# Graph kernel on one Trainium2 core: totals of the first edge loop from bf16 one-hots and three-part weights

## The chip, the cores and the metric

The kernel runs on one core of one Trainium2 chip. The metric is the device time of the whole program in microseconds (us), as the median of repeated runs. Its engines are PE (TensorE, matrix multiplies, with PEld for its weight loads), DVE (VectorE), ACT (ScalarE), POOL (GpSimd) and SP (SyncE, which only issues DMAs here). The engines run side by side and meet at semaphores.

## What is computed

The model has two graph layers, each followed by a feed-forward layer. There are 12500 nodes with 256 features, and 212500 edges that are sorted by destination. Only the first graph layer matters here:

```
h = x @ Wv + bv
q = h @ wq + bq
k = h @ wk + bk
e = q[src] + k[dst]
c = jnp.where(e > 0, e, NEG_SLOPE * e)
m = jax.ops.segment_max(c, dst, num_segments=n)
ex = jnp.exp(c - m[dst])
s = jax.ops.segment_sum(ex, dst, num_segments=n)
attn = ex / s[dst]
msg = h[src] * attn[:, None]
out = jax.ops.segment_sum(msg, dst, num_segments=n)
```

So every destination gets a softmax over its incoming edges, and the weighted sum of the rows of h that these edges point at. NEG_SLOPE is 0.2.

## The kernel before

`build` runs the stages one after the other. `edges0` is the stage that the change touches. It walks the sorted edges in items of 256 edges (831 rows of edges, cut again where a tile of 128 destinations ends, which makes 928 items). GROUP = 4 items make a turn, so that there are GROUPS = 232 turns; each item has CH = 2 columns of 128 edges, so that a turn has COLS = 8 columns.

Every engine runs its own program over the turns, and semaphores tie them together:

- POOL (`gather`, L642 to 654) issues eight indirect DMAs a turn (L652), one for each column. Each fetches 128 rows of h with their q from `hq_d` into the ring `R`, which holds four turns. Before it fills a place of the ring it waits until the sums of four turns ago are done.
- SP (`load`) fetches the destinations of the edges, repeated on all partitions (`drow`), and the marks where segments begin (`seg`).
- PE's turn (`step`, L722) first makes `edge_values` of the next turn: eight small bf16 matmuls that pick k by destination (L683), and two transposes of q out of `R` (L689), which wait for the gather. Then come `totals` of this turn (L708, into `pL`), `turn_maxima` of the next turn (L696, into `pM`) and `sums` of this turn (L719, eight products of 128x128 by 128x256 in fp32, into `pA`). The name `e_pS` in rows is the bank that holds both k and q.
- ACT (`weights`) makes the weights w = exp(dd) (L744) and multiplies the one-hot matrices `OH` by them (L748), which gives `W` in fp32. `factors` (L757) and `rescale` (L765) bring the sums to the running maximum.
- DVE's turn (`step`, L896) runs `scans` of the next turn (L813 to 821: maxima forward and backward within segments), `maxima` of this turn (L846 to 870, a chain of small steps that reads `pL`), with `shifts` of the next turn (L830 to 839) filled into its gaps, then the one-hots of the turn after (L795, L802), and `merge` of the last turn (L877, and L888 four times, which adds to the accumulator `acc`).

The order within each engine is written out by hand: `fill` and `between` are called in the gaps of `maxima` and `merge`. `m_v` counts the small steps of DVE; each step that depends on the one before it waits for that count. `load_tiles` reads four tile numbers into DVE's registers in the first gap of `maxima`.

`totals` needs two numbers for each destination and item: the total weight, and the total of weight times stabiliser (the value `c[:, 1]` that was subtracted before the exponential). Both come from one fp32 product of `W` with two extra columns of `R`: ONECOL, which is set to 1 once (L781), and SCOL, into which DVE copies the stabilisers every turn (L838).

## Time and profile before

| | us |
|---|---|
| median of 3 runs | 6981.23 (6979.09 to 6981.49) |
| the profiled execution, its own time | 6980.19 |
| its span, first to last instruction | 6978.1 |
| mean granted clock of TensorE, share of full | 0.839 |
| edge loop of this stage, about | 230 to 2629 |

The span is cut into 40 slices of 174.5 us on the page; the stage fills slices 2 to 15. The page gives the busy time of each engine and the costliest groups of instructions. For a stage inside the span, the views that are restricted to a stretch are of more use: groups of instructions with the idle time ahead of them and who ended it, and the instructions in order of time. "Issue" as a releaser is time in which the engine waited for nothing that the profile shows.

### The profile page before, as it was taken

The page shows a single profiled execution, that of the slowest core. Times are in us where ns is not written, and L with a number is a line of the kernel's source. Part 1 is how long each engine was busy: PE and PEld are TensorE (multiplying, and loading weights), DVE is VectorE, ACT ScalarE, POOL GpSimd, SP SyncE. Part 2 cuts the span into 40 slices and gives each one's busy share as a digit, 9 for nine tenths or more (in the row PEclk, how much of TensorE's full clock was granted, in tenths as well). Part 3 has the DMA queues.
Part 4 walks back from the last instruction along what each step waited for, and adds up shares of the span by engine and source line. Part 5 has one row for each costly group of instructions (what it writes and reads, how often), then busy time and mean ns, then how long its engine had stood idle before and what let it go on. Part 6 is the DMA issues. An engine that isn't in the chain of part 4 may idle for free. (4 is left out here: it accounts for less than half of the span.)

```text
span 6978.1 us, 135595 instructions
## 1 busy us (share of the span) xinstructions
PE 5683.9 (81%) x27521; PEld 4651.4 (67%) x27523; DVE 4875.9 (70%) x15126; ACT 3629.8 (52%) x10138; POOL 4108.1 (59%) x4853
## 2 busy tenths in 40 slices
PE   7588889888898885799989777777777787776499
PEld 4477777767777670699965566666666666654398
DVE  5677777777777775333346788888888889888622
ACT  4344444444444443433321687888887887864133
POOL 4677777777777774100011677777777777754122
PEclk9677766777767765899999899999999999987699
DMA  5444444444444445211135888888888888865211
GB/s 147 114 129 130 129 129 128 129 129 128 129 129 129 129 120 191 81 54 54 54 111 186 267 289 285 285 287 288 287 287 287 286 288 285 287 214 188 74 54 47
DMA packets 628641, 1211.86 MB, mean 174 GB/s; under 512 B 107668, under 2 KB 334856, under 8 KB 628582
## 3 DMA queue, kind: packets, MB, share of 16 engines
q0 software_dynamic: 244608, 752.35, 35.2%
q1 hardware_dynamic: 299348, 343.26, 16.3%
q10 hardware_dynamic: 84626, 115.60, 4.8%
q8 instruction: 21, 0.34, 0.0%
q14 instruction: 38, 0.31, 0.0%
HBM read 1074.36 MB, written 136.43 MB: 174 GB/s over the span
## 5 line engine op out<-in xcount | busy, mean ns | idle before, releaser
L652 POOL DMA_INDIRECT e_R<-hq_d,e_idx x1856 | 1803.2, 972 | 558.1 <-issue 554.9
L1643 POOL DMA_INDIRECT h_R<-qv_d,h_idx x1856 | 1762.5, 950 | 555.6 <-issue 520.8
L1694 PE MATMUL h_pA<-h_R,h_OH 128*128 128x256 f32 x3712 | 1021.4, 437 | 499.5 <-ACT h_OH L1743 402.3
L719 PE MATMUL e_pA<-e_R,e_W 128*128 128x256 f32 x3712 | 1380.8, 552 | 0.0
L1694 PEld LDWEIGHTS h_pA<-h_R,h_OH 128*128 128x128 f32 x3712 | 797.8, 220 | 721.7 <-ACT h_OH L1743 396.4
L719 PEld LDWEIGHTS e_pA<-e_R,e_W 128*128 128x128 f32 x3712 | 1053.6, 291 | 238.0
L1679 PE MATMUL h_pK<-h_kt,h_OHT 128*128 128x256 f32 x3712 | 848.7, 381 | 25.2 <-DMA h_kt<-k_d 16.3
L1679 PEld LDWEIGHTS h_pK<-h_kt,h_OHT 128*128 128x128 f32 x3712 | 704.9, 191 | 131.4 <-DVE h_prod L1771 18.9
L757 ACT ACTIVATE e_ab<-e_dab 128x8 f32<-128x8 f32 x232 | 48.4, 209 | 1380.7 <-DVE e_dab L869 1380.7
L1743 ACT ACTIVATE h_OH<-h_OH,h_ssum,h_minus 128x128 f32<-128x128 f32 x1856 | 739.4, 480 | 7.8
L1771 DVE TENSOR_TENSOR h_prod<-h_pK,h_R 128x1024 f32<-128x1024 f32 x464 | 561.5, 1220 | 247.7 <-DMA h_R<-qv_d,h_idx 247.1
L748 ACT ACTIVATE e_W<-e_OH,e_w 128x128 f32<-128x128 bf16 x1856 | 567.3, 388 | 7.6
L1732 ACT ACTIVATE h_OH<-iota,h_dcol 128x128 f32<-128x128 f32 x1856 | 564.0, 386 | 0.1
L1777 DVE TENSOR_REDUCE h_sc<-h_prod 128x32 f32<-128x1024 f32 x464 | 541.8, 1209 | 0.0
L1784 DVE TENSOR_TENSOR h_R<-h_R,h_ex 128x1024 f32<-128x1024 f32 x464 | 535.6, 1196 | 1.3
L708 PEld LDWEIGHTS e_pL<-e_R,e_W 128*128 128x128 f32 x3712 | 499.6, 215 | 19.6
L708 PE MATMUL e_pL<-e_R,e_W 128*128 128x2 f32 x3712 | 507.4, 267 | 0.0
L1255 ACT ACTIVATE gh<-gpH,gb 128x128 f32<-128x128 f32 x784 | 245.6, 364 | 437.7 <-PE gpH L1210 437.7
L361 POOL TENSOR_TENSOR grs<-gve,half 128x1 f32<-128x1 f32 x98 | 53.9, 550 | 699.3 <-DVE gve L354 699.3
L888 DVE SCALAR_TENSOR_TENSOR acc<-acc,e_ab,e_tmp 128x257 f32 x928 | 454.7, 490 | 14.8 <-DVE acc L888 1.9
L802 DVE TENSOR_SCALAR e_OH<-iota_b,e_dcol 128x128 bf16<-128x128 bf16 x1856 | 402.2, 266 | 0.0
L1795 DVE TENSOR_TENSOR acc<-acc,h_pA 128x256 f32 x928 | 389.3, 420 | 16.0 <-PE h_pA L1694 4.0
(317 smaller groups left out, 8683.8 us busy)
## 6 DMA issues: line engine op xcount, KB each, us to landing
h_kt<-k_d SPq DMA_DIRECT2D x928, 128.0 KB
e_drow<-drow_d SPq DMA_DIRECT2D x232, 256.0 KB
h_drow<-drow_d SPq DMA_DIRECT2D x232, 256.0 KB, 5.9
e_R<-hq_d,e_idx POOLq DMA_INDIRECT x1856
h_R<-qv_d,h_idx POOLq DMA_INDIRECT x1856
x_d<-f_x ACTq DMA_DIRECT2D x98, 256.0 KB, 2.3
gxrow<-x_d SPq DMA_DIRECT2D x98, 256.0 KB, 2.6
qv_d<-p_qvk ACTq DMA_DIRECT2D x98, 256.0 KB, 2.1
```

Of the source, the lines that this page charges most:

```text
L652: g.indirect_dma_start(R[:, r, n // CH, n % CH, 0:D + 1], None, s.hq_d[:, :], bass.IndirectOffsetOnAxis(ap=idx[:, h, u % IRUN, n:n + 1], a ...
L708: last = pe.matmul(pL[:, n // CH, :], W[:, u % 2, n, :], R[:, u, n // CH, n % CH, ONECOL:HCOLS], start=n % CH == 0, stop=n % CH == CH - 1)
L719: last = pe.matmul(pA[:, u % 2, half, n % 2, :], W[:, u % 2, n * CH + j, :], R[:, u, n, j, 0:D], start=j == 0, stop=j == CH - 1)
L748: act.activation(W[:, u % 2, n, :], OH[:, u % 2, n, :], ACT.Copy, scale=w[:, u % 2, n:n + 1]).then_inc(m_W, 1)
L1643: g.indirect_dma_start(R[:, r, n // CH, n % CH, :], None, s.qv_d[:, :], bass.IndirectOffsetOnAxis(ap=idx[:, k, r, n:n + 1], axis=0)).then_ ...
L1679: last = pe.matmul(pK[:, n, j, :], OHT[:, u % 2, n, j * P:(j + 1) * P], kt[:, u % 2, n, :], start=True, stop=True)
L1694: last = pe.matmul(pA[:, n // 2, n % 2, :], OH[:, u % 2, n * CH + j, :], R[:, u % DEEP, n, j, D:], start=j == 0, stop=j == CH - 1)
L1732: last = act.activation(OH[:, u % 2, n, :], s.iota[:, :], ACT.Abs, bias=dcol[:, u % 2, n:n + 1], scale=-1.0)
L1743: last = act.activation(OH[:, u % 2, n, :], OH[:, u % 2, n, :], ACT.Relu, bias=ssum[:, n:n + 1], scale=minus[:, n:n + 1])
L1771: v.tensor_tensor(prod[:, n, :, :], pK[:, 2 * n:2 * n + 2, :, :].rearrange("p n c d -> p (n c) d"), R[:, u % DEEP, 2 * n:2 * n + 2, :, 0:D ...
L1777: return v.tensor_reduce(sc[:, n * 2 * CH:(n + 1) * 2 * CH, :], prod[:, n, :, :].rearrange("p c (h d) -> p (c h) d", d=HD), X, ALU.add)
L1784: v.tensor_tensor(rv, rv, ex[:, n * 2 * CH:(n + 1) * 2 * CH, :].unsqueeze(3) .to_broadcast([P, 2 * CH, HEADS, HD]), ALU.mult).then_inc(m_V, 1)
```

## The change

The two totals no longer come from `W`. PE multiplies the plain one-hots `OH` (bf16) with a bf16 matrix of six columns for each column of edges: weight and weight times stabiliser, each split into three bf16 parts whose sum is the fp32 number. DVE makes the parts in a new function `split`: one product w * c, then round, subtract, round, subtract, round. Parts 0 to 3 of these six steps stand in the four gaps of `merge`, parts 4 and 5 behind it. `pL` becomes four times two times three numbers wide, and a reduction at the head of `maxima` adds the three parts into `tot`. The extra columns of `R`, the memset, the wait of POOL for it, the copy of the stabilisers and the copy of `pL` are gone. `totals` waits for `m_parts` in place of `m_W`, and `sums` now waits for `m_W` itself. In `maxima` the steps keep their order, but move by one gap against `fill`, and the step that waits for `dab` gets one more link.

```diff
@@ -601,9 +601,11 @@
         z = sb("e_z", [P, 2, GROUP, CH])
         c = sb("e_c", [P, 2, GROUP, CH])
         dd = sb("e_dd", [P, COLS])
-        w = sb("e_w", [P, 2, COLS])
+        w = sb("e_w", [P, 2, 2, COLS])
+        rest = sb("e_rest", [P, 2, 2, COLS])
+        parts = sb("e_parts", [P, COLS, 2, KPARTS], BF16)
         rl = sb("e_rl", [P, GROUP])
-        ltmp = sb("e_ltmp", [P, 2, GROUP])
+        tot = sb("e_tot", [P, 2, GROUP, 2])
         none = sb("e_none", [P, GROUP])
         sn = sb("e_sn", [P, GROUP])
         run = sb("e_run", [P, GROUP + 1])
...
@@ -698,15 +700,15 @@
                     last.then_inc(m_mxe, 1)
 
                 def totals(i, u):
+
                     b = RING * i + u
+                    pe.wait_ge(m_parts, b + 1)
+                    if before(i, u, RING):
+
+                        pe.wait_ge(m_dab, b)
                     for n in range(COLS):
-
-                        pe.wait_ge(m_W, COLS * b + n + 1)
-                        if n == 0 and before(i, u, RING):
-
-                            pe.wait_ge(m_dab, b)
-                        last = pe.matmul(pL[:, n // CH, :], W[:, u % 2, n, :], R[:, u, n // CH, n % CH, ONECOL:HCOLS],
-                                         start=n % CH == 0, stop=n % CH == CH - 1)
+                        last = pe.matmul(pL[:, n // CH, :, :], OH[:, u % 2, n, :], parts[:, n, :, :], start=n % CH == 0,
+                                         stop=n % CH == CH - 1)
                     last.then_inc(m_l, 1)
 
                 def sums(i, u, half):
...
@@ -715,6 +717,7 @@
 
                         pe.wait_ge(m_tmp, (b - 2) * GROUP + 2 * half + 2)
                     for n in (2 * half, 2 * half + 1):
+                        pe.wait_ge(m_W, COLS * b + (n + 1) * CH)
                         for j in range(CH):
                             last = pe.matmul(pA[:, u % 2, half, n % 2, :], W[:, u % 2, n * CH + j, :],
                                              R[:, u, n, j, 0:D], start=j == 0, stop=j == CH - 1)
...
@@ -741,11 +744,11 @@
                     if not first(i) or u >= 2:
 
                         act.wait_ge(m_sum, 2 * (b - 1))
-                    act.activation(w[:, u % 2, :], dd[:, :], ACT.Exp).then_inc(m_w, 1)
+                    act.activation(w[:, u % 2, 0, :], dd[:, :], ACT.Exp).then_inc(m_w, 1)
                     act.wait_ge(m_w, b + 1)
                     act.wait_ge(m_oh, b + 1)
                     for n in range(COLS):
-                        act.activation(W[:, u % 2, n, :], OH[:, u % 2, n, :], ACT.Copy, scale=w[:, u % 2, n:n + 1]
+                        act.activation(W[:, u % 2, n, :], OH[:, u % 2, n, :], ACT.Copy, scale=w[:, u % 2, 0, n:n + 1]
                                        ).then_inc(m_W, 1)
 
                 def factors(i, u):
...
@@ -835,7 +837,6 @@
                                                ).then_inc(m_z, 1)
                     else:
                         v.wait_ge(m_z, 2 * b + 2)
-                        v.tensor_copy(R[:, u, :, :, SCOL], c[:, 1, :, :])
                         v.tensor_tensor(dd[:, :], c[:, 0, :, :], c[:, 1, :, :], ALU.subtract).then_inc(m_dd, 1)
 
                 def maxima(i, u, base, fill):
...
@@ -843,38 +844,59 @@
 
                     b = RING * i + u
                     v.wait_ge(m_l, b + 1)
-                    v.tensor_scalar(rl[:, :], pL[:, :, 0], 1e-30, None, ALU.max).then_inc(m_v, 1)
-
-                    v.tensor_scalar(none[:, :], pL[:, :, 0], 0.5, -BIG, ALU.is_lt, ALU.mult)
+                    v.tensor_reduce(tot[:, u % 2, :, :], pL[:, :, :, :], X, ALU.add).then_inc(m_v, 1)
                     fill(0)
                     v.wait_ge(m_v, base + 1)
-                    v.reciprocal(rl[:, :], rl[:, :]).then_inc(m_v, 1)
+                    v.tensor_scalar(rl[:, :], tot[:, u % 2, :, 0], 1e-30, None, ALU.max).then_inc(m_v, 1)
+
+                    v.tensor_scalar(none[:, :], tot[:, u % 2, :, 0], 0.5, -BIG, ALU.is_lt, ALU.mult)
                     fill(1)
                     v.wait_ge(m_v, base + 2)
-                    v.tensor_tensor(sn[:, :], pL[:, :, 1], rl[:, :], ALU.mult).then_inc(m_v, 1)
+                    v.reciprocal(rl[:, :], rl[:, :]).then_inc(m_v, 1)
                     fill(2)
                     v.wait_ge(m_v, base + 3)
-                    v.tensor_tensor(sn[:, :], sn[:, :], none[:, :], ALU.add).then_inc(m_v, 1)
+                    v.tensor_tensor(sn[:, :], tot[:, u % 2, :, 1], rl[:, :], ALU.mult).then_inc(m_v, 1)
                     fill(3)
                     v.wait_ge(m_v, base + 4)
+                    v.tensor_tensor(sn[:, :], sn[:, :], none[:, :], ALU.add).then_inc(m_v, 1)
+                    v.wait_ge(m_v, base + 5)
                     v.tensor_tensor_scan(run[:, 1:GROUP + 1], s.fresh[:, ds(b * GROUP, GROUP)], sn[:, :],
                                          run[:, 0:1], ALU.add, ALU.max).then_inc(m_v, 1)
-                    v.tensor_copy(ltmp[:, u % 2, :], pL[:, :, 0])
-                    v.wait_ge(m_v, base + 5)
+                    fill(4)
+                    v.wait_ge(m_v, base + 6)
                     v.tensor_tensor(old[:, :], run[:, 0:GROUP], s.fresh[:, ds(b * GROUP, GROUP)], ALU.add
                                     ).then_inc(m_v, 1)
-                    fill(4)
-                    v.wait_ge(m_v, base + 6)
+                    v.wait_ge(m_v, base + 7)
                     v.tensor_tensor(dab[:, 0, :], old[:, :], run[:, 1:GROUP + 1], ALU.subtract)
                     v.tensor_tensor(dab[:, 1, :], sn[:, :], run[:, 1:GROUP + 1], ALU.subtract).then_inc(m_dab, 1)
                     v.tensor_copy(run[:, 0:1], run[:, GROUP:GROUP + 1]).then_inc(m_v, 1)
 
+                def split(i, u, part):
+
+                    b = RING * i + u
+                    base = LINKS_P * b
+                    if part == 0:
+                        v.wait_ge(m_w, b + 1)
+                        v.tensor_tensor(w[:, u % 2, 1, :], w[:, u % 2, 0, :], c[:, 1, :, :].rearrange("p n c -> p (n c)"),
+                                        ALU.mult).then_inc(m_split, 1)
+                        return
+                    v.wait_ge(m_split, base + part)
+                    old = w[:, u % 2, :, :] if part < 3 else rest[:, 0, :, :]
+                    k = (part - 1) // 2 if part < 5 else KPARTS - 1
+                    bf = parts[:, :, :, k].rearrange("p c w -> p w c")
+                    if part == 5:
+                        v.tensor_copy(bf, rest[:, 1, :, :]).then_inc(m_parts, 1)
+                    elif part % 2:
+                        v.tensor_copy(bf, old).then_inc(m_split, 1)
+                    else:
+                        v.tensor_tensor(rest[:, k, :, :], old, bf, ALU.subtract).then_inc(m_split, 1)
+
                 def merge(i, u, base, tiles, between=None):
 
                     b = RING * i + u
                     h = u % 2
                     v.wait_ge(m_ab, b + 1)
-                    v.tensor_tensor(tmp[:, h, :, D], ltmp[:, h, :], ab[:, h, 1, :], ALU.mult).then_inc(m_v, 1)
+                    v.tensor_tensor(tmp[:, h, :, D], tot[:, h, :, 0], ab[:, h, 1, :], ALU.mult).then_inc(m_v, 1)
                     for n in range(GROUP):
                         if between:
                             between(n)
...
@@ -920,9 +942,16 @@
                         def between(n):
                             if ahead:
                                 select_columns(*ahead, (COLS - GROUP + n,))
+                            if following:
+                                split(*following, n)
                         merge(*past, base, tiles, between)
                     else:
                         select_columns(*ahead, range(COLS - GROUP, COLS))
+                        for part in range(GROUP):
+                            split(*following, part)
+                    if following:
+                        for part in range(GROUP, LINKS_P + 1):
+                            split(*following, part)
 
                 for u in (0, 1):
                     copy_destinations(0, u)
...
@@ -931,6 +960,8 @@
                 scans(0, 0, 0)
                 for part in range(3):
                     shifts(0, 0, LINKS_S, part)
+                for part in range(LINKS_P + 1):
+                    split(0, 0, part)
                 turns(v, GROUPS, RING, step, peel_last=True)
                 merge(*LAST_TURN, (GROUPS - 1) * LINKS + LINKS_S + LINKS_M, load_tiles(nc, s, ENGINE.DVE, GROUPS - 1))
 
```

How the change moves the instructions, at three places. `ISA` is a register instruction of an engine's own sequencer; a row with xN stands for N alike.

PE, from the transposes of the next turn to the sums of this one, before:

```order
L689 MATMUL e_pS<-ident,e_R 4x128 [waits e_g3]
L689 MATMUL e_pS<-ident,e_R 4x128
L708 MATMUL e_pL<-e_R,e_W 128x2 [waits e_dab,e_W]
L708 MATMUL e_pL<-e_R,e_W 128x2 [waits e_W] x7
L696 MATMUL e_pM<-ident,e_mx 128x4 [waits e_mx]
L696 MATMUL e_pM<-ident,e_mx 128x4
L719 MATMUL e_pA<-e_R,e_W 128x256 [waits e_tmp]
L719 MATMUL e_pA<-e_R,e_W 128x256 x3
```

and with the change:

```order
L691 MATMUL e_pS<-ident,e_R 4x128 [waits e_g3]
L691 MATMUL e_pS<-ident,e_R 4x128
L710 MATMUL e_pL<-e_parts,e_OH 128x6 [waits e_dab,e_parts]
L710 MATMUL e_pL<-e_parts,e_OH 128x6 x7
L698 MATMUL e_pM<-ident,e_mx 128x4 [waits e_mx]
L698 MATMUL e_pM<-ident,e_mx 128x4
L722 MATMUL e_pA<-e_R,e_W 128x256 [waits e_W,e_tmp]
L722 MATMUL e_pA<-e_R,e_W 128x256
```

The eight fp32 products with `W` have become eight bf16 products with `OH`; they wait for the parts, and no longer for `W`, whose wait is now ahead of the sums.

DVE, the last step of `merge` and the head of the next turn's `scans`, before:

```order
L802 TENSOR_SCALAR e_OH<-iota_b,e_dcol 128x128 [waits e_old]
L888 ISA [waits e_v,e_tmp]
L888 SCALAR_TENSOR_TENSOR acc<-acc,e_ab,e_tmp 128x257
L813 SCALAR_TENSOR_TENSOR e_fwd<-e_seg,e_pS 4x256 [waits e_q]
L814 SCALAR_TENSOR_TENSOR e_bwd<-e_seg,e_pS 4x256
```

and with the change:

```order
L804 TENSOR_SCALAR e_OH<-iota_b,e_dcol 128x128 [waits e_old]
L890 CAST e_parts<-e_rest 128x2x8 [waits e_split]
L910 ISA [waits e_v,e_tmp]
L910 SCALAR_TENSOR_TENSOR acc<-acc,e_ab,e_tmp 128x257
L892 TENSOR_TENSOR e_rest<-e_rest,e_parts 128x16 [waits e_split]
L888 CAST e_parts<-e_rest 128x2x8 [waits e_split]
L815 SCALAR_TENSOR_TENSOR e_fwd<-e_seg,e_pS 4x256 [waits e_q]
```

One step of `split` stands ahead of each addition to `acc`, and the last two (a subtraction and a cast) stand behind the last addition, ahead of the scans.

DVE, the chain of small steps that reads the totals (`maxima`, with `shifts` in its gaps), before:

```order
L846 TENSOR_SCALAR e_rl<-e_pL 128x4 [waits e_l]
L848 TENSOR_SCALAR e_none<-e_pL 128x4
L141 TENSOR_LOAD tile_i
L141 ISA x8
L830 TENSOR_TENSOR e_z<-e_pM,e_kS 128x8 [waits e_v,e_mxe]
L851 RECIPROCAL e_rl<-e_rl 128x4 [waits e_v]
L834 SCALAR_TENSOR_TENSOR e_c<-e_z 128x16 [waits e_z]
L854 TENSOR_TENSOR e_sn<-e_pL,e_rl 128x4 [waits e_v]
L838 COPY e_R<-e_c 128x8 [waits e_z]
L839 TENSOR_TENSOR e_dd<-e_c 128x8
L857 TENSOR_TENSOR e_sn<-e_sn,e_none 128x4 [waits e_v]
L784 CAST e_dcol<-dst_t 128x8
```

and with the change:

```order
L847 TENSOR_REDUCE e_tot<-e_pL 128x8 [waits e_l]
L141 TENSOR_LOAD tile_i
L141 ISA x8
L832 TENSOR_TENSOR e_z<-e_pM,e_kS 128x8 [waits e_v,e_mxe]
L850 TENSOR_SCALAR e_rl<-e_tot 128x4 [waits e_v]
L852 TENSOR_SCALAR e_none<-e_tot 128x4
L836 SCALAR_TENSOR_TENSOR e_c<-e_z 128x16 [waits e_z]
L855 RECIPROCAL e_rl<-e_rl 128x4 [waits e_v]
L840 TENSOR_TENSOR e_dd<-e_c 128x8 [waits e_z]
L858 TENSOR_TENSOR e_sn<-e_tot,e_rl 128x4 [waits e_v]
L786 CAST e_dcol<-dst_t 128x8
L861 TENSOR_TENSOR e_sn<-e_sn,e_none 128x4 [waits e_v]
```

A reduction has come in ahead of the load of the tile numbers (L141), the first two steps of the chain have moved behind it, and the copy of the stabilisers into `R` is gone.

## Rows read from the trace of the kernel before

**Rows 1.** Page: busy time of each engine over the span.
```profile
PE 5683.9 (81%) x27521; PEld 4651.4 (67%) x27523; DVE 4875.9 (70%) x15126; ACT 3629.8 (52%) x10138; POOL 4108.1 (59%) x4853
```

**Rows 2.** Busy time by stretch: us, busy (count) per engine, granted clock, DMA share, GB/s.
```profile
230.00:2625.00 2395.00, 2043.08 (x10208) 1720.39 (x10208) 1705.85 (x8117) 988.78 (x3248) 1816.52 (x1915) 0.72 0.46 128
```

**Rows 3.** Groups of instructions, 260 to 2600 us: count, busy, mean ns, idle before, releasers.
```profile
L652 POOL DMA_INDIRECT e_R<-hq_d,e_idx x1830 | 1778.5, 972 | 549.6 <-issue 547.2 <-POOL e_idx L636 1.5 <-PE e_pA L719 0.9
...
L719 PE MATMUL e_pA<-e_R,e_W 128*128 128x256 f32 x3660 | 1362.9, 552 | 0.0
...
L708 PE MATMUL e_pL<-e_R,e_W 128*128 128x2 f32 x3664 | 499.4, 267 | 0.0
...
L888 DVE SCALAR_TENSOR_TENSOR acc<-acc,e_ab,e_tmp 128x257 f32 x912 | 446.8, 490 | 12.1 <-issue 0.3
...
L813 DVE TENSOR_TENSOR_SCAN e_fwd<-e_seg,e_pS 4x256 f32<-4x256 f32 x229 | 154.5, 674 | 229.6 <-PE e_pS L689 229.6
...
L689 PE MATMUL e_pS<-ident,e_R 128*4 128x128 f32 x458 | 89.0, 277 | 312.4 <-DMA e_R<-hq_d,e_idx 312.4
...
L683 PE MATMUL e_pS<-k,e_OHT 128*128 x1832 | 81.9, 165 | 0.0
...
L838 DVE COPY e_R<-e_c 128x8 f32<-128x8 f32 x228 | 44.2, 194 | 0.0
...
L846 DVE TENSOR_SCALAR e_rl<-e_pL 128x4 f32<-128x4 f32 x229 | 37.0, 162 | 56.5 <-PE e_pL L708 52.7
...
L816 DVE TENSOR_REDUCE e_kS<-e_pS 128x8 f32<-128x24 f32 x229 | 33.2, 145 | 0.0
```

**Rows 4.** Line 652 in the same stretch: shortest, median and longest duration in ns.
```profile
L652 POOL DMA_INDIRECT e_R<-hq_d,e_idx x1830: 942/949/1239, 259.4 to 2599.5; - x183
```

**Rows 5.** Page: the second edge loop's gather.
```profile
L1643 POOL DMA_INDIRECT h_R<-qv_d,h_idx x1856 | 1762.5, 950 | 555.6 <-issue 520.8
```

**Rows 6.** Order of time, a turn at the higher clock: start us, us, engine, line, idle before.
```profile
1512.33 1.90 PE L708 MATMUL e_pL<-e_R,e_W 128*128 128x2 f32 x16
...
1512.53 0.68 DVE L813 TENSOR_TENSOR_SCAN e_fwd<-e_seg,e_pS 4x256 f32<-4x256 f32 x1 [0.27 <-PE e_pS L689]
...
1514.27 0.16 DVE L846 TENSOR_SCALAR e_rl<-e_pL 128x4 f32<-128x4 f32 x1
...
1515.97 0.17 DVE L830 TENSOR_TENSOR e_z<-e_pM,e_kS 128x8 f32<-128x8 f32 x1 [1.48 <-issue]
...
1519.15 0.49 DVE L888 SCALAR_TENSOR_TENSOR acc<-acc,e_ab,e_tmp 128x257 f32 x1
...
1519.29 1.17 POOL L652 DMA_INDIRECT e_R<-hq_d,e_idx  x1 [0.30 <-issue]
```

**Rows 7.** Order of time, a turn at the lower clock.
```profile
1502.31 2.71 PE L708 MATMUL e_pL<-e_R,e_W 128*128 128x2 f32 x16
...
1505.06 0.16 DVE L846 TENSOR_SCALAR e_rl<-e_pL 128x4 f32<-128x4 f32 x1 [0.77 <-PE e_pL L708]
...
1505.26 6.06 PE L719 MATMUL e_pA<-e_R,e_W 128*128 128x256 f32 x16
...
1510.52 0.49 DVE L888 SCALAR_TENSOR_TENSOR acc<-acc,e_ab,e_tmp 128x257 f32 x1
...
1510.53 0.94 POOL L652 DMA_INDIRECT e_R<-hq_d,e_idx  x1 [0.30 <-issue]
```

**Rows 8.** Order of time, a scan of four columns just ahead of a gather.
```profile
1168.54 0.29 DVE L860 TENSOR_TENSOR_SCAN e_run<-fresh,e_run,e_sn 128x4 f32<-128x4 f32 x1
...
1168.63 1.02 POOL L652 DMA_INDIRECT e_R<-hq_d,e_idx  x1 [0.30 <-issue]
```

**Rows 9.** Order of time, the end of the loop.
```profile
2608.21 0.38 PE L689 MATMUL e_pS<-ident,e_R 128*4 128x128 f32 x2 [1.69 <-DMA e_R<-hq_d,e_idx]
...
2619.09 0.16 DVE L846 TENSOR_SCALAR e_rl<-e_pL 128x4 f32<-128x4 f32 x1 [1.86 <-PE e_pL L708]
...
2628.73 0.49 DVE L888 SCALAR_TENSOR_TENSOR acc<-acc,e_ab,e_tmp 128x257 f32 x1 [0.21 <-DVE acc L888]
```

17 lines of the change are left out of this document (8 added, 9 removed).

## The prediction, made before the changed kernel ran

> **What bounds the kernel now.** I read the views in this order. The page's busy times come first, and they invite the wrong answer: PE is the busiest engine with 81% of the span, DVE has 70%, and POOL only 59% [rows 1]. The change takes work from PE and gives some to DVE, so one has to look at the stage itself. From 230 to 2625 us PE is busy for 2043 us of 2395, DVE for 1706 and POOL for 1817, and TensorE's granted clock is 0.72 of full, a mixture of its two levels of 1.2 and 2.4 GHz [rows 2]. Busy shares still don't tell who waits for whom. That is told by the idle columns of the groups [rows 3]. The gathers (L652) are busy for 1778.5 us of the 2340 us between 260 and 2600 and idle for 549.6; of the idle time 547.2 is "issue", waiting for nothing that the profile shows, and only 0.9 is a wait for PE. Together that is 2328 us, 99.5% of the stretch. POOL does nothing else: a gather takes 0.972 us and 0.300 us pass before the next, eight of them make 10.18 us a turn, and 232 turns make 2361 us. The other engines wait for it: PE sits 312.4 us ahead of the transposes (L689) until the gathered rows are there, 1.36 us a turn over 229 turns, and DVE sits 229.6 us ahead of its scans (L813), 1.00 us a turn, until those transposes are done [rows 3]. So the loop goes at the pace at which POOL makes gathers, and PE's 81% is work that is done inside that pace.
>
> **PE's part.** Removed are the 16 fp32 passes of L708 a turn: 499.4 us over 229 turns, 2.18 us each. Added are eight bf16 products. The nearest row is L683, eight bf16 products a turn with 0.165 us each [rows 3]; laid end to end they are 1.32 us, and they overlap in part, so PE gets back 0.9 us a turn or more. Where would it go? Behind the totals stands `turn_maxima`, which waits for DVE's scans. In a turn at the higher clock the totals start at 1512.33 and take 1.90, to 1514.23, and DVE, which began its scans at 1512.53, asks for the totals at 1514.27 without a wait [rows 6]. In a turn at the lower clock they take 2.71, and DVE waits 0.77 us for them [rows 7]. Over all turns this wait is 56.5 us, 0.25 a turn [rows 3]. It should go: 1.32 us are shorter than the 1.7 us that DVE's scans take. What is late next is the gathered rows, as before; the time gained becomes a longer wait for them. On the path: 0 us.
>
> **The new wait of PE for the parts.** Behind it are queued the totals, `turn_maxima` and the sums. The parts are done at the end of DVE's turn, ahead of its scans, and `turn_maxima` needs the end of those scans anyway, 1.7 us later. So the wait for the parts ends first, also where DVE is late. The wait for `W` has moved to the sums, and is over before them: the totals waited for it before without idle time (0.0 ahead of L708). 0 us.
>
> **DVE's part.** Added are six steps of `split` and a reduction, removed are two copies. The steps are of 8 or 16 numbers a partition. The copy L838, of 8 numbers, takes 0.194 us, the longest such row, and the reduction L816 0.145 [rows 3]. I bound the cost from above by adding full durations: 6 x 0.194 + 0.145 - 0.194 (L838) - 0.145 (the copy of `pL`, taken at the shortest row) = 0.97 us a turn. Such steps overlap partly where they don't depend on each other, and a dependent pair costs a little more, so I keep 0.97 as the upper bound and take 0.75. The wait of `split` for w is no new one: ACT makes w directly behind `ab`, which `merge` has waited for already, and behind that wait only the additions to `acc` are queued. The cover is DVE's idle time: 1.00 us a turn ahead of the scans, and the 0.25 us of waiting for the totals, together 1.25 us. 0.97 fits into it, with at least 0.28 left. On the path: 0 us. Each 0.1 us a turn beyond the cover would cost 23 us.
>
> **Collisions of DVE with the gathers.** This is the one term that can reach POOL. The median gather takes 0.949 us, the longest 1.239, and the mean is 0.972 [rows 3, 4]: 0.023 us on 1856 gathers is 43 us of the program. The second edge loop has a mean of 0.950 with the same operation [rows 5], so the 43 us belong to what runs beside the gathers here. In order of time one sees what: an addition to `acc` (L888) starts at 1519.15, a gather starts 0.14 later and takes 1.17 [rows 6]; where the gather starts only 0.01 behind such an addition it takes 0.94 [rows 7]. So a gather that starts inside the first third of a microsecond of a long DVE step is held up. That is a matter of phase, and the change shifts phases: the totals no longer make DVE late now and then, and the additions to `acc` move by some hundredths. From both sides: with no such collision the program gains 43 us; with one a turn at the full 0.29 it loses 232 x (0.29 - 0.184), 25 us, and with two a turn 92 us. What would chance give? There are five long steps a turn (four L888, one L795), each closed for 0.29 us, in a rhythm of 1.27 us, with a mean loss of half of 0.29: 5 x 0.29 x 0.145 / 1.27 = 0.166 us a turn. The trace has 8 x 0.023 = 0.184. So the present phases are neither lucky nor unlucky, and I take 0 for the shift, with about 20 us to either side.
>
> The six short steps add chances of their own. A scan of four numbers just ahead of a gather made it 1.02 us long, 0.07 over the median [rows 8]. Six such windows of 0.07 us cost 6 x 0.07 x 0.035 / 1.27 = 0.012 us a turn, 3 us in all. I take 3. The Trainium skill ("SBUF — State Buffer", section "Who interferes with whom") says that a DVE instruction with two SBUF inputs contends with a GpSimd instruction that reads SBUF, and one in a 2-port mode with any, and that the loser is blocked for the whole instruction; the trace agrees on who is held, but a hold of 0.29 us beside an addition of 0.49 is shorter than the whole instruction.
>
> **Start and end of the loop.** The first gather is ahead of one wait less, which I take at nothing. Behind the last gather there is a tail from 2608.21 to 2629.22, in which PE and DVE do set the pace. There DVE waits 1.86 us for the totals of the last turn [rows 9], because they wait for all of `W`. The parts are ready sooner, but the steps of `split` stand ahead. Between 0 and -1.9 us, I take -1.
>
> **Sum.** 6980.2 (the profiled execution's own time) + 0 (PE) + 0 (DVE) + 0 (shift of phases) + 3 (short steps) - 1 (tail) = 6982.2. The median of the runs is 1.0 above that execution, so 6983. A measurement of this kernel can tell about 0.2%, 14 us, from no change.
>
> **Rivals.** (a) PE is relieved and the loop gets faster. For it speaks PE's 81%. It would be 232 x 0.86 us, 200 us, and give 6780. Against it stands that POOL waits 0.9 us in all for PE: 0.03.
>
> (b) Phases get lucky. DVE's turn is tied to the landing of the gathered rows, so a phase, once good, can stay good in all turns. Between 14 and 43 us faster, 6955 for the middle: 0.19.
>
> (c) Phases get unlucky, one or two hits in each turn: 14 to 60 us slower, 7010: 0.18.
>
> (d) Each of the six short steps holds a gather for its whole duration. With 0.194 us each that is 6 x 0.194 x 0.097 / 1.27 = 0.089 us a turn, 21 us, instead of my 3, and gives 7001: 0.05. The Trainium skill's rule on shared access, named above, would have it so.
>
> (e) DVE's turn outgrows POOL's. It decides from 1.25 us a turn on; at 1.45 us it costs 46 us and gives 7026. For it: the parts end with two dependent steps, and the chain has one link more. Against it: my bound from full durations is 0.97. Another way to the same end is the clock: with less work PE may stay at its lower level in all turns. From the start of the totals to the end of the sums PE takes 9.0 us there, 1502.31 to 1511.32 [rows 7]; less the 0.77 that DVE waited, and with 1.32 at most for the k values and 0.38 for the transposes [rows 9], that is 9.9 us, still below 10.18. The Trainium skill ("TensorE: Matmul & The Clock Gate", section "HAM oscillation — how this bites in real kernels") says that idle gaps of PE bring the lower clock back, which speaks for that half of this rival. Together 0.07.
>
> **How the numbers follow.** My forecast (gathers set the pace, collisions as now, 6983 with 6969 to 6997) has 0.48. Faster by over 0.2%: (a) and (b), 0.22. Slower: (c), (d), (e), 0.30. The range of 6950 to 7020 leaves out (a), the outer quarter of (b), the outer third of (c) and half of (e), 0.17 together.
>
> **What would show it.** L652's group should again fill over 99% of its stretch, with a wait for PE near 0, and its mean against its median gives the collisions directly. The idle time ahead of L813 should fall from 1.00 to about 0.5 us a turn, that ahead of the reduction of `pL` to near 0, and PE's ahead of the transposes should grow. DVE's scans without any idle time ahead would prove (e); a gather that waits for PE would prove that the loop is bound elsewhere, and me wrong.

## The result, and the profile after

| | before | after |
|---|---|---|
| median of five runs, same chip, us | 6979.09 (6977.78 to 6981.49) | 6943.59 (6941.73 to 6946.43) |
| span of the profiled execution, us | 6978.1 | 6942.0 |
| mean granted clock, share of full | 0.839 | 0.852 |

The changed kernel is faster: ratio 0.9948 with a 95% interval of 0.9934 to 0.9963, 35.5 us. The forecast was 6983 with a range from 6950 to 7020, so the time lies 6 us below the range.

The page of the changed kernel: busy time of each engine, the queue that carries instructions (packets, MB, share), and the gathers of the two edge loops (count, busy, mean ns, idle before):

```profile
PE 5182.7 (75%) x25665; PEld 4146.7 (60%) x25667; DVE 4931.3 (71%) x16285; ACT 3629.7 (52%) x10138; POOL 4067.2 (59%) x4853
...
q14 instruction: 314, 2.57, 0.1%
...
L655 POOL DMA_INDIRECT e_R<-hq_d,e_idx x1856 | 1768.1, 953 | 557.9 <-issue 543.6
L1674 POOL DMA_INDIRECT h_R<-qv_d,h_idx x1856 | 1756.7, 946 | 555.0 <-issue 524.1
```

PE lost 501 us of work against [rows 1]. That is fourteen times the gain, so it can't be read off as the cause. The first gather row answers to the L652 row of the page before, which was this:

```profile
L652 POOL DMA_INDIRECT e_R<-hq_d,e_idx x1856 | 1803.2, 972 | 558.1 <-issue 554.9
```

The idle time is the same, and the gathers themselves are 35.1 us shorter, 972 to 953 ns each. The span fell by 36.1 us. So the gain is in how long a gather takes, not in a wait.

Groups of instructions of the changed kernel, 260 to 2560 us (the loop ends 33 us sooner, so the stretch is a little shorter than in [rows 3]):

```profile
L655 POOL DMA_INDIRECT e_R<-hq_d,e_idx x1826 | 1739.3, 953 | 548.4 <-issue 535.0 <-PE e_pA L722 13.4
...
L815 DVE TENSOR_TENSOR_SCAN e_fwd<-e_seg,e_pS 4x256 f32<-4x256 f32 x228 | 153.0, 671 | 201.9 <-issue 174.6 <-PE e_pS L691 27.2
...
L691 PE MATMUL e_pS<-ident,e_R 128*4 128x128 f32 x456 | 87.9, 275 | 251.6 <-DMA e_R<-hq_d,e_idx 251.6
...
L710 PE MATMUL e_pL<-e_parts,e_OH 128*128 128x6 bf16 x1824 | 80.0, 166 | 74.9 <-DVE e_parts L888 74.8
...
L698 PE MATMUL e_pM<-ident,e_mx 4*128 4x4 f32 x458 | 69.6, 220 | 470.3 <-DVE e_mx L821 470.3
...
L847 DVE TENSOR_REDUCE e_tot<-e_pL 128x8 f32<-128x24 f32 x229 | 38.6, 169 | 0.1
```

Busy and idle time of the gathers together are 2287.7 us of 2300, 99.5%, as before: POOL still sets the pace. PE's totals take 0.35 us a turn in place of 2.18, and what PE gained it now waits for, 2.05 us a turn for the maxima that DVE's scans make (L698, which was L696 and waited 14.2 us in all before; its row stands below). DVE's wait for the totals is gone (0.1 ahead of L847). One row is new in kind: ahead of its scans (L815) DVE stands idle for 174.6 us for which nothing in the profile is responsible ("issue"); that was a wait for PE before [rows 3]. In order of time it is one stop in every fourth turn. The row of L696 in the kernel before, 260 to 2600 us:

```profile
L696 PE MATMUL e_pM<-ident,e_mx 4*128 4x4 f32 x458 | 79.2, 241 | 14.2 <-DVE e_mx L819 4.9
```

DVE's scans and additions of the changed kernel, and beside them POOL's gathers (two excerpts, start us, us, engine, line, idle before):

```profile
1505.18 0.49 DVE L910 SCALAR_TENSOR_TENSOR acc<-acc,e_ab,e_tmp 128x257 f32 x1
1505.82 0.48 DVE L910 SCALAR_TENSOR_TENSOR acc<-acc,e_ab,e_tmp 128x257 f32 x1
1506.46 0.48 DVE L910 SCALAR_TENSOR_TENSOR acc<-acc,e_ab,e_tmp 128x257 f32 x1
1507.10 0.48 DVE L910 SCALAR_TENSOR_TENSOR acc<-acc,e_ab,e_tmp 128x257 f32 x1
1511.09 0.68 DVE L815 TENSOR_TENSOR_SCAN e_fwd<-e_seg,e_pS 4x256 f32<-4x256 f32 x1 [3.18 <-issue]
...
1520.26 0.67 DVE L815 TENSOR_TENSOR_SCAN e_fwd<-e_seg,e_pS 4x256 f32<-4x256 f32 x1
```
```profile
1505.55 0.95 POOL L655 DMA_INDIRECT e_R<-hq_d,e_idx  x1 [0.30 <-issue]
1506.81 0.96 POOL L655 DMA_INDIRECT e_R<-hq_d,e_idx  x1 [0.30 <-issue]
```

Two things are to be seen. DVE stops for 3.18 us ahead of one scan. The next turn begins 9.17 us later without any idle time: between two stops DVE runs faster than POOL, whose turn is 10.03 us, and makes up for it. And the gathers start 0.37 and 0.35 us behind an addition, and take 0.95 and 0.96. In [rows 6] one started 0.14 behind and took 1.17.

Over the stretch from 300 to 2400 us I paired the start of each gather with the start of the long DVE step ahead of it. In the kernel before, by the time between the two starts (to 0.01 us):

| gather starts behind the addition by, us | it takes, us |
|---|---|
| 0 to 0.06 | 0.95 |
| 0.10 | 1.22 |
| 0.12 | 1.20 |
| 0.16 | 1.15 |
| 0.20 | 1.11 |
| 0.24 | 1.07 |
| 0.28 | 1.02 |
| 0.36 and more | 0.95 to 0.96 |

A gather that starts between 0.1 and 0.3 us behind an addition ends about 1.31 us behind the addition's start, whenever it started. That is as if something of it were held off until about 0.36 us behind the addition's start (1.31 less 0.95); what is held inside the gather no row shows. Before, 145 gathers of that stretch took 1.0 us or more behind an addition and lost 31.1 us in all. After, it is 12 gathers and 1.3 us.

A held gather also saves the next one. In the turn of [rows 6], two additions and one gather further on:

```profile
1520.41 0.49 DVE L888 SCALAR_TENSOR_TENSOR acc<-acc,e_ab,e_tmp 128x257 f32 x1
```
```profile
1520.77 0.95 POOL L652 DMA_INDIRECT e_R<-hq_d,e_idx  x1 [0.30 <-issue]
```

The gather before it ended 0.22 us late, so this one starts 0.36 us behind its addition, past the window. Of the 145 held gathers 120 have a next gather that is two additions further on; it starts 0.35 us behind on average, and 6 of them are held. Of 207 turns 133 have one such hold, 6 have two and 68 none. So the additions hardly ever cost more than one hold a turn, and the kernel before has it in two turns of three.

So the question for the runs is whether this, and not PE's relief, is the cause, and what moved the phase.

### The profile page after: what moved, and what is told of

Read it like the earlier page. It is cut to its first block and busy times, and to the rows that moved or that the text cites. A ratio compares the mean times of both kernels' runs of the same rounds, so it can differ in the third digit from the quotient of the medians.

```text
span 6942.0 us, 133502 instructions
## 1 busy us (share of the span) xinstructions
PE 5182.7 (75%) x25665; PEld 4146.7 (60%) x25667; DVE 4931.3 (71%) x16285; ACT 3629.7 (52%) x10138; POOL 4067.2 (59%) x4853
## 3 DMA queue, kind: packets, MB, share of 16 engines
q0 software_dynamic: 244608, 752.35, 35.5%
## 5 line engine op out<-in xcount | busy, mean ns | idle before, releaser
L655 POOL DMA_INDIRECT e_R<-hq_d,e_idx x1856 | 1768.1, 953 | 557.9 <-issue 543.6
L1674 POOL DMA_INDIRECT h_R<-qv_d,h_idx x1856 | 1756.7, 946 | 555.0 <-issue 524.1
L1725 PE MATMUL h_pA<-h_R,h_OH 128*128 128x256 f32 x3712 | 1036.1, 441 | 481.1 <-ACT h_OH L1774 391.7
L722 PE MATMUL e_pA<-e_R,e_W 128*128 128x256 f32 x3712 | 1279.3, 519 | 0.0
L722 PEld LDWEIGHTS e_pA<-e_R,e_W 128*128 128x128 f32 x3712 | 980.7, 271 | 214.9
L804 DVE TENSOR_SCALAR e_OH<-iota_b,e_dcol 128x128 bf16<-128x128 bf16 x1856 | 440.4, 273 | 2.0
L698 PE MATMUL e_pM<-ident,e_mx 4*128 4x4 f32 x464 | 70.5, 220 | 475.6 <-DVE e_mx L821 475.6
L1241 PEld LDWEIGHTS gpH<-gxT,gw 128*128 128x128 f32 x3136 | 367.7, 193 | 7.8 <-ACT gxT L1276 2.8
```

The lines of the kernel that those rows point to most:

```text
L655: g.indirect_dma_start(R[:, r, n // CH, n % CH, :], None, s.hq_d[:, :], bass.IndirectOffsetOnAxis(ap=idx[:, h, u % IRUN, n:n + 1], axis=0) ...
L722: last = pe.matmul(pA[:, u % 2, half, n % 2, :], W[:, u % 2, n * CH + j, :], R[:, u, n, j, 0:D], start=j == 0, stop=j == CH - 1)
L1241: last = pe.matmul(pH[n // 2][:, n % 2, :], f.w1[:, k, n * P:(n + 1) * P], xT[:, u % 2, k, :], start=k == 0, stop=k == KD - 1)
L1674: g.indirect_dma_start(R[:, r, n // CH, n % CH, :], None, s.qv_d[:, :], bass.IndirectOffsetOnAxis(ap=idx[:, k, r, n:n + 1], axis=0)).then_ ...
L1725: last = pe.matmul(pA[:, n // 2, n % 2, :], OH[:, u % 2, n * CH + j, :], R[:, u % DEEP, n, j, D:], start=j == 0, stop=j == CH - 1)
```

## The experiments

Four explanations stand against each other. H: gathers are held up by long DVE steps, and the change moved the additions out of the gathers' starts. P: PE's relief shortens the loop. C: it is DVE's new stop, which loosens DVE from the landing of the rows. N: the split alone, by its place between the additions, spreads them. Times are medians, with the ratio to the kernel before, run in turn with them on the same chip (its medians there: 6979.67 for the first four, 6982.09 for the next four, 6975.7 for three, 6966.9 for the last). A table with the holds of all of them stands behind the last one.

**The split alone.** The kernel before, with the six steps of `split` on DVE, whose parts nobody reads.

```diff
                             if ahead:
                                 select_columns(*ahead, (COLS - GROUP + n,))
+                            if following:
+                                split(*following, n)
```

> The kernel before with the six steps of the split on DVE added at the places where the change puts them; nobody reads their result, and the totals are made from W as before. Theory H (hold-ups): the loop's time is that of POOL's gathers, and the change gained because the new DVE timeline keeps its long steps away from the starts of gathers. The loop of DVE is now as long in code as with the change, so it should also stand still once in four turns for about 3 us, and the gathers' mean should move away from 0.972, towards the 0.953 of the change; the time then follows as 1856 x (mean - 0.972). With the mean at 0.953 it is about 6945. Theory P (PE's relief made the gain): 6980 or a little above, since PE has all its work back.

Measured: 6978.52 us (6973.67 to 6986.11), ratio 0.9999 [0.9990, 1.0009]. Page and groups of this kernel:

```profile
q14 instruction: 314, 2.57, 0.1%
...
L655 POOL DMA_INDIRECT e_R<-hq_d,e_idx x1856 | 1802.5, 971 | 557.9 <-issue 548.0
```

No gain, and gathers of 971 ns, though the stop is there with its 314 packets. N and C fall as causes of their own. What I had expected under H, a mean that moves away from 0.972, did not come; the time is the one that I had put down for P. Taken alone, this run speaks for P.

**PE's part alone.** The changed kernel, where `split` runs for the first turn only; the totals use the parts of the first turn in all turns, so the split of the other turns is left out.

```diff
-                            if following:
-                                split(*following, n)
...
-                    pe.wait_ge(m_parts, b + 1)
+                    pe.wait_ge(m_parts, 1)
+                    pe.wait_ge(m_w, b + 1)
```

> The changed kernel with the parts made only once, ahead of the loop, so that the totals of all later turns are made from stale parts (left out: the split of all turns but the first). PE's relief alone, and DVE without the six steps and without their code. Theory P: at least the full gain, 6944 or less. Theory H: PE's relief gives nothing by itself; what the time is depends on the phases of DVE alone. DVE is locked to the landing of the rows in every turn, as before, and without the waits for the totals its additions to acc start some 6.5 us behind its scans, in the reach of a gather's start: mean of the gathers 0.965 to 0.985, time 6970 to 7005.

Measured: 6968.96 us (6966.32 to 6972.58), ratio 0.9986 [0.9976, 0.9995]. Groups of this kernel:

```profile
L655 POOL DMA_INDIRECT e_R<-hq_d,e_idx x1856 | 1788.1, 963 | 558.1 <-issue 542.5 <-PE e_pA L723 10.3 <-POOL e_idx L639 5.2
...
L816 DVE TENSOR_TENSOR_SCAN e_fwd<-e_seg,e_pS 4x256 f32<-4x256 f32 x232 | 156.5, 675 | 339.7 <-PE e_pS L691 339.7
```

All of PE's relief, with the changed chain of small steps on DVE, brings about 10 us (3 to 17 by the interval), a third of the gain, and again in the length of the gathers. It is well short of what P asks for, and just below the ranges that I had put down for H, in time (6970) and in mean (965). 0 and 10 don't add up to 35: the parts of the change don't act as costs that can be summed.

**The products of the totals four times.** The changed kernel with each of the eight products done four times over, 32 a turn.

```diff
-                    for n in range(COLS):
+                    for n in [m for _ in range(4) for m in range(COLS)]:
```

> The changed kernel with the eight products of the totals made four times over, the last time counting: PE gets 24 products a turn more, about as much time as the old fp32 totals took. Theory P: most of the gain is lost, 6970 to 6980. Theory H: PE has idle time at that place (it waits 470 us in all for the scans), so nothing moves unless DVE is made late; 6944 within 8.

Measured: 6943.42 us (6943.33 to 6946.72), ratio 0.9950 [0.9934, 0.9967], the same as the changed kernel. Groups of this kernel:

```profile
L655 POOL DMA_INDIRECT e_R<-hq_d,e_idx x1856 | 1769.1, 953 | 558.1 <-issue 547.4 <-PE e_pA L722 9.8 <-POOL e_idx L639 1.0
...
L710 PE MATMUL e_pL<-e_parts,e_OH 128*128 128x6 bf16 x7424 | 222.4, 166 | 73.7 <-DVE e_parts L888 73.6
...
L698 PE MATMUL e_pM<-ident,e_mx 4*128 4x4 f32 x464 | 70.6, 220 | 332.8 <-DVE e_mx L821 332.8
```

PE works 141 us more, and its wait for the maxima gets shorter by as much (475.6 to 332.8 over the whole program). That is a third of PE's relief in this group (507.4 us before, 81.5 after), not nearly all of it as I had expected of the edit. The rest would fit into the 332.8 us too, but that was not run. For the part that was given back P is refuted: it doesn't reach the time. The next run refutes P without PE's relief at all.

**The kernel before with a delay of DVE.** A memset of 256 numbers a partition at the head of `merge`, which writes a tile that nobody reads; nothing of the change is in it.

```diff
                     v.wait_ge(m_ab, b + 1)
+                    v.memset(pad[:, :], 0.0)
```

> The kernel before with one idle DVE step ahead of merge in every turn (a memset of 256 columns, about 0.2 us), so that the four additions to acc come later by that much. Theory H: the phases of all turns move, and the mean of the gathers with them, in one or the other direction by 0.01 or more, 20 us or more in the time, though no work was taken away; the time follows 6980 + 1856 x (mean - 0.972). Theory P: no change, 6980 within 5, or slightly slower.

Measured: 6951.65 us (6948.29 to 6954.68), ratio 0.9959 [0.9945, 0.9974]. Groups, and two pairs in order of time:

```profile
L653 POOL DMA_INDIRECT e_R<-hq_d,e_idx x1856 | 1772.7, 955 | 558.0 <-issue 546.1 <-PE e_pA L720 6.6 <-POOL e_idx L637 5.4
...
L877 DVE MEMSET e_pad<- 128x256 f32 x232 | 63.1, 272 | 1.1 <-issue 1.1
```
```profile
1506.57 0.48 DVE L890 SCALAR_TENSOR_TENSOR acc<-acc,e_ab,e_tmp 128x257 f32 x1
...
1507.83 0.48 DVE L890 SCALAR_TENSOR_TENSOR acc<-acc,e_ab,e_tmp 128x257 f32 x1
```
```profile
1506.60 0.95 POOL L653 DMA_INDIRECT e_R<-hq_d,e_idx  x1 [0.30 <-issue]
1507.85 0.95 POOL L653 DMA_INDIRECT e_R<-hq_d,e_idx  x1 [0.30 <-issue]
```

This is the clearest run of the study. DVE gets 63 us of useless work, nothing gets lighter, and the kernel is 28 us faster. The gathers now start 0.03 and 0.02 behind additions, on the near side of the window. The rows also show why one can hit or miss so wholly: every second addition falls 1.26 us behind the one before it (1506.57 and 1507.83), and gathers follow each other at 1.25. So the offset of one gather to its addition is that of the next one too, as long as the first is not held.

**Further delays.** The same memset in the changed kernel, and one of 512 numbers in both. The edit is the one above.

> The changed kernel with one idle DVE step (a memset of 256 columns, about 0.2 us) ahead of merge in every turn. Theory H: the phases that the change happened to land in are left again; the mean of the gathers rises from 0.953 to 0.96 or more, and the time with it, 6942 + 1856 x (mean - 0.953): 6955 to 6985. PE does the same work as with the change. Rival P: the gain stays, 6944 within 5.

Measured: 6968.5 us (6965.67 to 6972.15), ratio 0.9983 [0.9973, 0.9992], gathers of 965 ns, as H had it.

> The kernel before with a memset of 512 columns (about 0.5 us) ahead of merge. DVE's own turn grows from 8.9 to 9.4 us, still under the 10.05 that eight gathers take without hold-ups. Theory H: the time follows the mean of the gathers alone, 6978 + 1856 x (mean - 0.972), somewhere between 6935 and 7010, and POOL never waits for PE. Rival (DVE is the bound from some 9 us a turn on): 0.5 us x 232 slower, 7090.

Measured: 6970.98 us (6961.49 to 6979.96), ratio 0.9986 [0.9977, 0.9996], gathers of 964 ns in the profiled execution, which is the fastest of the ten.

> The changed kernel with the same memset of 512 columns. Theory S: the change has spent most of DVE's cover, because DVE now also stands still for 3.1 us once in four turns while code is loaded; four turns take DVE 39.3 us of the 40.2 that POOL needs, and with 4 x 0.4 us more DVE is the bound by some 0.7 us in four turns: 6944 + 58 x 0.7, about 6985, with waits of POOL for PE that the profile shows (over 30 us). Rival: the stand-still is covered whatever is added, and only the mean of the gathers decides (POOL waits for PE under 15 us).

Measured: 7004.54 us (6995.33 to 7007.5), ratio 1.0036 [1.0022, 1.0050]. Groups of the last one:

```profile
L656 POOL DMA_INDIRECT e_R<-hq_d,e_idx x1856 | 1784.5, 961 | 593.9 <-issue 556.5 <-PE e_pA L723 36.6 <-POOL e_idx L640 0.8
...
L816 DVE TENSOR_TENSOR_SCAN e_fwd<-e_seg,e_pS 4x256 f32<-4x256 f32 x232 | 155.4, 670 | 195.4 <-issue 176.5 <-PE e_pS L692 18.9
```

A delay that gains 28 us in the kernel before takes back most of the gain in the changed one, and twice that delay does less good in the kernel before. That is what a phase does. The changed kernel with 512 numbers shows a second limit: POOL is idle for 36 us more, and it is now PE's sums, behind DVE, that it waits for. The wait is what I had expected (over 30 us), the time is 20 us above my 6985. The kernel before took the same 0.485 us a turn without one microsecond more of idle time (557.8). So the changed kernel has spent most of DVE's cover.

**Second input of the additions from PSUM.** The kernel before, where the additions take their second input from a constant tile in PSUM. The sums of the turn are thereby not added to `acc`; all else is done, with the same duration of an addition.

```diff
-                        v.scalar_tensor_tensor(a, a, ab[:, h, 0, n:n + 1], tmp[:, h, n:n + 1, :], ALU.mult,
+                        v.scalar_tensor_tensor(a, a, ab[:, h, 0, n:n + 1], pZ[:, :, :], ALU.mult,
```

> The kernel before, where the four additions to acc take their second input from a fixed PSUM tile of ones in place of e_tmp (left out: the sums are not added to acc). The additions keep their place and nearly their length, but have one SBUF tensor as input in place of two. Theory R (a gather's start is held by a DVE step that reads two SBUF tensors): the hold-ups of 1.04 to 1.24 us beside additions go, the mean falls to 0.955 or below, and the time to 6945 or below. Rival (any long DVE step with SBUF input or output holds it): mean 0.965 to 0.98, 6965 to 6990.

Measured: 6947.49 us (6945.43 to 6954.15), ratio 0.9957 [0.9940, 0.9973]. Two pairs in order of time:

```profile
1503.90 0.48 DVE L892 SCALAR_TENSOR_TENSOR acc<-acc,e_ab,e_pZ 128x257 f32 x1
...
1505.15 0.48 DVE L892 SCALAR_TENSOR_TENSOR acc<-acc,e_ab,e_pZ 128x257 f32 x1
```
```profile
1504.04 0.95 POOL L654 DMA_INDIRECT e_R<-hq_d,e_idx  x1 [0.31 <-issue]
1505.30 0.95 POOL L654 DMA_INDIRECT e_R<-hq_d,e_idx  x1 [0.30 <-issue]
```

The gathers' mean is 955 ns (1772.7 us in all), as expected for the theory of two inputs in SBUF; the time is 2.5 us above the 6945 that I had put down. The gathers start 0.14 and 0.15 behind an addition, inside the window, and take 0.95, where [rows 6] had 1.17 at the same 0.14. The additions are as long as before. H has its mechanism: it is the second input in SBUF that holds the gather. The Trainium skill ("SBUF — State Buffer", section "Who interferes with whom") says that a DVE instruction with two SBUF inputs contends with a GpSimd instruction that reads SBUF and one with a single SBUF input, outside the 2-port modes, doesn't; for the additions the trace agrees, by these pairs. It also says that the loser is blocked for the whole instruction; here the hold is over about 0.36 us behind the start of a step of 0.49.

**The same as a complete kernel.** ACT rescales the sums in place in PSUM, DVE's additions read them there, and the column with the total is added by a step of its own, whose inputs are both in SBUF. Nothing is left out. Two waits change with it: PE's sums wait until DVE's additions of two turns ago are done, and DVE's additions wait for ACT in pairs.

```diff
-                        act.activation(tmp[:, u % 2, n, 0:D], pA[:, u % 2, n // 2, n % 2, :], ACT.Copy,
+                        act.activation(pA[:, u % 2, n // 2, n % 2, :], pA[:, u % 2, n // 2, n % 2, :], ACT.Copy,
...
-                        v.scalar_tensor_tensor(a, a, ab[:, h, 0, n:n + 1], tmp[:, h, n:n + 1, :], ALU.mult,
+                        v.scalar_tensor_tensor(a[:, :, D:D + 1], a[:, :, D:D + 1], ab[:, h, 0, n:n + 1], tmp[:, h, n:n + 1, D:D + 1], ALU.mult,
+                                               ALU.add)
+                        v.scalar_tensor_tensor(a[:, :, 0:D], a[:, :, 0:D], ab[:, h, 0, n:n + 1], pA[:, h, n // 2, n % 2:n % 2 + 1, :], ALU.mult,
```

> The kernel before, with ScalarE rescaling the sums in place in PSUM, so that VectorE's additions take their second input from PSUM (the column with the total is added by a small step of its own). Nothing is left out. VectorE gets four steps of about 0.1 us more per turn, 0.4 to 0.5 us, which lie in its cover of 1.25 us, if the longer loop body brings no stand-still. Theory of the hold-ups: the gathers that start 0.08 to 0.28 us behind an addition are no longer held, mean at most 0.955 us, 6940 to 6950 us in all. Rival that TensorE's relief matters: TensorE's work is as before, so no gain, about 6980. Rival that VectorE has no room: idle time of GpSimd ahead of the gathers that VectorE or TensorE ends, and about 7000.

Measured: 6949.2 us (6943.94 to 6949.91), ratio 0.9959 [0.9945, 0.9972]. Groups of this kernel, then two long steps of DVE and the gathers behind them:

```profile
L652 POOL DMA_INDIRECT e_R<-hq_d,e_idx x1856 | 1777.8, 958 | 557.7 <-issue 545.1 <-PE e_pA L719 11.6 <-POOL e_idx L636 1.0
```
```profile
593.53 0.49 DVE L795 TENSOR_SCALAR e_OHT<-e_drow,part 128x1024 bf16<-128x1024 bf16 x1
...
1528.32 0.47 DVE L890 SCALAR_TENSOR_TENSOR acc<-acc,e_ab,e_pA 128x256 f32 x1
```
```profile
593.72 1.11 POOL L652 DMA_INDIRECT e_R<-hq_d,e_idx  x1 [0.30 <-issue]
...
1528.41 0.94 POOL L652 DMA_INDIRECT e_R<-hq_d,e_idx  x1 [0.30 <-issue]
```

A gather 0.09 behind an addition takes 0.94, where it took about 1.2 before, and of the 80 gathers between 300 and 2400 us that started 0.1 to 0.3 us behind an addition none took more than 0.95. But the mean is 958, 3 ns above the bound that I had set. The first pair shows what is left: the row one-hots (L795), a single bf16 input of 1024 numbers, hold a gather in the same way (0.19 behind, 1.11), and their phase is now a worse one. The same section of the Trainium skill's page "SBUF — State Buffer" names such a step too, one in a 2-port mode, as one that contends; these rows agree, if that is the mode L795 runs in, which no row shows.

> The kernel of b_psum_acc with the 256 element memset at the head of VectorE's turn, 0.27 us per turn. If only the place of the additions in time decides, and the PSUM input does nothing, the time moves again by ten microseconds or more. If the PSUM input takes the holds away wherever the additions fall, it stands within 7 us of b_psum_acc, as long as VectorE's turn stays under GpSimd's 10.07 us.

Measured: 6964.86 us (6955.52 to 6973.1), ratio 0.9983 [0.9974, 0.9992]. Groups of this kernel:

```profile
L653 POOL DMA_INDIRECT e_R<-hq_d,e_idx x1856 | 1768.8, 953 | 577.9 <-issue 552.1 <-PE e_pA L720 25.0 <-POOL e_idx L637 0.8
```

The expectation of at most 7 us of difference was missed, but not by holds: the gathers are 9 us shorter still, and no addition holds one. POOL's idle time went up by 20 us, 13 of it a wait for PE's sums. The condition that I had attached, that DVE stays under POOL's turn, wasn't met: ahead of its scans DVE waits 17.1 us for PE's transposes, where it was 229.6 in the kernel before [rows 3].

> The changed kernel with the same edit, to see whether the two gains add up. It has only 4 holds left to take away in the stretch that was read, so no more than 1 us is to be had from them. VectorE is busy or standing still for 39.3 us of GpSimd's 40.2 us per four turns, and the small steps bring 1.6 to 2 us: VectorE becomes the bound, with the gathers waiting on TensorE's first product, 6980 to 7030 us. If VectorE's stand-still were not a cost, it would stay near 6943.

Measured: 7052.42 us (7049.81 to 7053.65), ratio 1.011 [1.0095, 1.0126]. Groups of this kernel:

```profile
L655 POOL DMA_INDIRECT e_R<-hq_d,e_idx x1856 | 1770.9, 954 | 660.6 <-issue 545.8 <-PE e_pA L722 114.0 <-POOL e_idx L639 0.8
```

The two gains don't add up. There was nothing left to win on the holds, and the wait for PE's sums, behind DVE, went from 13.4 to 114.0 us. The time is even 22 us above what I had put as the end. DVE, ahead of its scans, waits only 18.4 us for PE's transposes. So a DVE that was 70% busy before is the bound here, with four more steps a turn that take 0.22 us each as they stand and not the 0.1 that I had put. How much of it comes from the new wait of PE's sums for DVE's additions wasn't taken apart.

**Longer code, without the change.** The kernel before, with eleven memsets of one column ahead of the scans of each turn, which write a tile that nobody reads. That makes DVE's loop body of four turns 44 instructions longer, 338 in place of 294 (counted in the order of the program, register instructions included), as many as in the changed kernel.

```diff
+                    for n in range(11):
+                        v.memset(pad[:, n:n + 1], 0.0)
                     v.wait_ge(m_q, b + 1)
```

> The kernel before, with eleven memsets of one column ahead of VectorE's scans in each turn, which write a tile that nobody reads. They do next to nothing, but make VectorE's loop body of four turns longer by 44 instructions, from 294 to 338, as many as in the changed kernel. Nothing is left out. If it is the length of the body that makes VectorE stand still, the page shows some 310 packets on the instruction queue in place of 38, and VectorE loses about 3 us once per four turns. If the stand-still comes from what the split's steps do, or from their waits, there are 38 packets and no stand-still. The memsets take 0.06 to 0.15 us each, 0.7 to 1.6 us a turn, against 1.25 us of cover: 6970 to 7000 us if they and the stand-still fit, up to 7060 if not.

Measured: 6966.2 us (6960.53 to 6968.07), ratio 0.9997 [0.9988, 1.0007]. Page and groups of this kernel:

```profile
q14 instruction: 314, 2.57, 0.1%
...
L653 POOL DMA_INDIRECT e_R<-hq_d,e_idx x1856 | 1800.5, 970 | 557.8 <-issue 549.6
```
```profile
L814 DVE MEMSET e_pad<- 128x1 f32 x2552 | 53.1, 59 | 155.3 <-issue 154.3
```

The stop is there, 154.3 us at the head of the body, with the same 314 packets of instructions; the kernel before had 38. The memsets do nothing, so it is the length of the body that brings it. Bodies of 298 instructions (the delays on the kernel before) had 39 or 40 packets and no stop, 318 (additions from PSUM) had 314 and the stop. (The traces have nine records more in four turns of each: 303 and 307 without the stop, 327 and 347 with it.) The Trainium skill ("Runtime: NRT & Kernel Launch", section "Instruction fetch mechanics") says that a taken branch whose target is not in the instruction memory waits for a fetch of it; a jump back to the head of a body that no longer fits would be that, and the place of the stop, once in four turns, agrees. The length doesn't: the page puts that memory at 512 instructions, and the stop came with 318. What decides between 298 and 318 no run here shows. Alone, the stop costs the kernel nothing, since POOL's pace covers it.

All of them side by side, gathers of 1.0 us or more between 300 and 2400 us by the long DVE step ahead of them, with the time lost against 0.947 (us lost, gathers in brackets for the additions), and the gathers' totals of the whole program in us:

| kernel | additions | row one-hots | maxima of the scans | gathers busy | idle before them | span |
|---|---|---|---|---|---|---|
| before | 31.1 (145) | 4.2 | 0.1 | 1803.2 | 558.1 | 6978.1 |
| after | 1.3 (12) | 0.1 | 0.1 | 1768.1 | 557.9 | 6942.0 |
| split alone | 26.6 (121) | 1.9 | 1.5 | 1802.5 | 557.9 | 6973.3 |
| PE's part alone | 12.3 (49) | 3.9 | 0.1 | 1788.1 | 558.1 | 6968.0 |
| totals four times | 2.3 (27) | 0 | 0.1 | 1769.1 | 558.1 | 6941.3 |
| before, delay 256 | 3.9 (15) | 5.3 | 1.5 | 1772.7 | 558.0 | 6949.8 |
| before, delay 512 | 20.2 (115) | 5.6 | 0.2 | 1789.9 | 557.8 | 6959.4 |
| after, delay 256 | 13.5 (107) | 0.1 | 1.1 | 1791.4 | 558.0 | 6964.5 |
| after, delay 512 | 6.4 (35) | 7.6 | 0.4 | 1784.5 | 593.9 | 6993.5 |
| before, constant in PSUM | 0 | 6.0 | 1.4 | 1772.7 | 558.1 | 6943.9 |
| before, additions from PSUM | 0 | 11.1 | 4.9 | 1777.8 | 557.7 | 6947.9 |
| the same with delay 256 | 0 | 7.0 | 1.8 | 1768.8 | 577.9 | 6962.4 |
| after, additions from PSUM | 0 | 5.2 | 2.2 | 1770.9 | 660.6 | 7047.8 |
| before, longer code | 23.7 (120) | 7.4 | 6.4 | 1800.5 | 557.8 | 6964.8 |

In most rows the span follows busy plus idle time of the gathers. From before to after that sum falls by 35.3 us and the span by 36.1. In the others they agree within 5 us, but for longer code (sum 3.1 less, span 13.3 less): of its 13.3 us, 4.2 lie ahead of the first gather and 6.3 behind the loop, where that edit does nothing. The kernel before took 6966.9 in the same runs.

## Why the prediction was wrong, point by point

**What bounds the kernel.** Right. POOL fills 99.5% of the stretch before and after, and four times the work for PE in the totals changed nothing.

**PE's part, 0 us.** Right on the path. PE got back 1.83 us a turn, more than the 0.9 or more that I had put. Where it went I had wrong: not into a longer wait for the gathered rows, which fell from 312.4 to 251.6 us [rows 3], but into one for DVE's maxima, 470.3 us (14.2 before). DVE no longer follows the landing of the rows in every turn.

**The new wait for the parts, 0 us.** Right: 74.9 us of PE's time, 0.33 a turn, inside a larger wait.

**DVE's part, 0 us.** Right in the result, wrong in its margin. The wait for the totals went as forecast, 56.5 to 0.1 us. The idle time ahead of the scans that is a wait for PE was to fall from 1.00 to about 0.5 us a turn; it fell to 27.2 / 228 = 0.12. The split's steps were put too high: DVE's busy time rose by 4931.3 - 4875.9 = 55.4 us [rows 1], 0.24 us a turn and not 0.75, because they overlap with the additions they stand between: the additions start 0.64 us apart with a step of the split between them, and started 0.63 apart without. What my sum lacked is the stop for instructions, 174.6 / 228 = 0.77 us a turn: I counted what the new instructions do, and not that they make the loop body longer. Of the cover of 1.25 us 0.24 went to the steps, 0.77 to the stop and 0.15 to POOL's shorter turn (35.3 / 232), which leaves 0.09; the row says 0.12. My bound of 0.97 and the stop together would have been more than the cover, so it was saved by one error against the other. The run with 512 numbers of delay shows how little was left.

**Collisions with the gathers, 0 us with 20 to either side.** This is the step that failed, by its size: it measured -35. The mechanism was right, also the shape ("starts inside the first third of a microsecond of a long DVE step"), and 43 us were named as what is to be had. Wrong was to take the present phases for the middle. I called them "neither lucky nor unlucky" because the average loss agreed with what chance would give, but the sum for chance was too high. It closed each long step for 0.29 us from its start on; measured is a window from 0.1 to 0.36. As an estimate from this, chance gives 5 x 0.26 x 0.13 / 1.25 = 0.135 us a turn, while additions and row one-hots cost (31.1 + 4.2) / 207 = 0.17. So there was more to win than to lose, 8 us for the middle. And a held gather pushes the next one past the window, so that two holds a turn by additions, which I had put on the slow side with 92 us, came in 6 turns of 207: the kernel before, with a hold in two turns of three, was itself near the unlucky end.

Nor does such a term average out over the turns. Two of the four additions stand at the same offset to their gathers, since their spacing, two times 0.63, is the gathers' 1.25, and the phase repeats from turn to turn. Over the kernels whose additions read both inputs from SBUF it was 31.1, 26.6, 23.7, 20.2, 13.5, 12.3, 6.4, 3.9, 2.3 and 1.3 us, anything from nearly nothing to what the kernel before had. I could have seen it in the trace of before: of 37 us that gathers of 1.0 us or more lost between 300 and 2400 us, 31 were lost behind the additions, and a term that hangs on one kind of step goes with the phase of that step. Which way it would go I could not have told; that it went to the good end is luck.

**Short steps, +3 us, and rival (d), 7001.** The gathers of 1.0 us or more without a long step ahead of them were 25 with 1.9 us lost before and 25 with 2.4 after. So +0.5, and (d) is refuted.

**The tail, -1 us.** From the end of the last gather to the end of the last addition the time fell by 1.6 us (the gathers end 30.9 us sooner, the loop 32.5). Right within its bounds.

**Rivals.** (b), lucky phases, is what came, near its far end: 14 to 43 us were named, 35 measured. It had 0.19, and the range cut off its outer quarter, where the time fell. (a), PE's relief, is refuted: POOL fills 99.5% of its stretch with or without it, and totals done four times cost nothing. (c) and (e) didn't come, but the changed kernel with the delay of 512 numbers is (e), and it lay less than half a microsecond a turn away: 0.272 us more brought no idle time to POOL, 0.485 brought 36 us.

**What stays open.** Why the change puts the gathers at 0.35 us behind the additions, and neither of its halves does: a phase follows from all durations on DVE, from the stop, and from where PE's rows land, and I can name no single one of them. Of the 36.1 us of span 3.6 lie behind the loop, where the change does nothing. A gather that nothing holds takes 949 ns in some executions and 946 in others, in both loops as a rule (median of the first loop: 949 before, 946 with the change, but 946 with the split alone and 949 with the totals four times). On 1856 gathers that is up to 5.6 us in each loop that belongs to the execution and not to the kernel; it is part of the 35.1 us here, and of the second loop's 5.8 (1762.5 to 1756.7). What sets it is open. And what inside a gather is held off wasn't seen, only when.

## What to carry to other kernels

Where one engine issues gathers back to back and another runs long two-input steps beside them, pair their starts before costing any edit: a few tenths of a microsecond of phase were worth nearly as much as the whole change here, and a useless 0.27 us step got four fifths of it. Such a gain is of the phase and not of the edit, so the next edit can lose it; taking the second input from PSUM removes it at any phase, if the engine has room. And a loop body has a length in instructions besides its time: count it when adding small steps, and look at the packets of the instruction queue afterwards.

## What the runs showed of the hardware that I had not expected

- An indirect gather that starts 0.1 to 0.3 us behind an addition (two fp32 inputs in SBUF, 257 numbers) ends about 1.31 us behind the addition's start, so 0.95 us becomes up to 1.24. One that starts within 0.06 us of it, or later than 0.36, is not held. With one of the inputs in PSUM none that started 0.1 to 0.3 us behind took more than 0.98.
- A bf16 step with one SBUF input of 1024 numbers (L795) holds gathers in the same way: 1.11 us at 0.19 behind. So does the step that joins the two scans (two inputs in SBUF, 4 partitions x 256), with a window that opens and closes sooner: 1.17 us at 0.06 behind, in the kernel with the longer code.
- A held gather shifts the next one, and so takes it out of the window: 6 of 120 were held in turn.
- DVE stood still for about 3 us once per pass through a loop body of 318 instructions or more, with near five packets of 8 KB on the instruction queue each time, and not with 298 or 294.
- The kernel before with 63 us more work on DVE, which was 70% busy, was 28 us faster.
